# Local attention blocks: another order of the last query tile's work on TensorE, one copy on VectorE, and projections in other banks

### What does this kernel compute?

```python
def _layer(x, wqkv, qs, ksc, wo, lg, lb, w1, b1, w2, b2):
    b, n, _ = x.shape
    h = shift_token(x)
    q, k, v = jnp.split(h @ wqkv, 3, axis=-1)
    ...
    q = l2norm(q) * qs
    k = l2norm(k) * ksc
    q, k = rotary_xpos(q, k)
    o = local_attention(q, k, v)      # softmax over two windows of 64 keys
    o = o.transpose(0, 2, 1, 3).reshape(b, n, INNER)
    x = x + o @ wo
    h = shift_token(x)
    mu = h.mean(-1, keepdims=True)
    var = h.var(-1, keepdims=True)
    h = (h - mu) / jnp.sqrt(var + 1e-05) * lg + lb
    h = h @ w1 + b1
    a, g = jnp.split(h, 2, axis=-1)
    h = a * jax.nn.gelu(g, approximate=False)
    return x + h @ w2 + b2
```

### What was edited?

In both blocks TensorE's list after the weighing of tile 0 is put in another order, and the lists of ScalarE and VectorE accordingly. VectorE now copies the turned probabilities of tile 1 (a new semaphore `p_copied_1`), the projections of the four tiles go to banks 5, 4, 5 and 3, the mask's matmuls in `score` come ahead of the wait for the copied queries and keys, and both halves of the gated part are handled side by side.

```diff
...
     IDLE = 5
     TURN, STAT, WIDE, THIRD = (7, 1), (6, 0), (4, 2), (5, 3)
     DOWN = (4, 5, 2, 3)
+    RES = (5, 4, 5, OUT)
     part = lambda c: slice(HALF * (c % 2), HALF * (c % 2) + HALF)
     own = lambda h: slice(HALF * h, HALF * h + HALF)
     value_at = lambda h, c: ps[0:HCH[c][1], STAT[h] if c < 2 else TURN[h], part(c)]
...
                 if t == 1:
                     pe.wait_ge(s.product, 3 * NT)
                     pe.wait_ge(s.squared, NT - 1)
-                elif t:
-                    pe.wait_ge(s.p_copied, t - 1)
-                pe.wait_ge(s.q_copied, t + 1)
-                pe.wait_ge(s.k_copied, t + 1)
+                elif t == 2:
+                    pe.wait_ge(s.p_copied, 1)
+                elif t == 3:
+                    pe.wait_ge(s.p_copied_1, 1)
+                else:
+                    pe.wait_ge(s.q_copied, 1)
+                    pe.wait_ge(s.k_copied, 1)
                 for a in range(2):
 
                     head = slice(64 * a, 64 * a + 64)
...
                             pe.matmul(ps[64 * half:64 * half + 64, SC(t) + a, :], m.eye_two[head, 0:64],
                                       m.mask[head, 1 - half:2 - half, :].to_broadcast([64, 4, P]), start=True,
                                       stop=False, skip_group_check=True)
+                pe.wait_ge(s.q_copied, t + 1)
+                pe.wait_ge(s.k_copied, t + 1)
                 for c in range(4):
                     for a in range(2):
                         for half in range(2):
...
                     pe.wait_ge(s.o_scaled, t)
                 if t == NT - 1:
                     pe.wait_ge(s.copied_half, 1)
+                elif t == 1:
+                    pe.wait_ge(s.p_copied_1, 1)
                 else:
-                    pe.wait_ge(s.p_copied, t + 1)
+                    pe.wait_ge(s.p_copied, t // 2 + 1)
                 for a in range(2):
                     if a and t == NT - 1:
-                        pe.wait_ge(s.p_copied, t + 1)
+                        pe.wait_ge(s.p_copied, NT - 1)
                     for c in range(4):
                         head = slice((2 * c + a) * HD1, (2 * c + a + 1) * HD1)
                         for half, values in enumerate((past, v)):
...
             def turn_out(t):
                 pe.wait_ge(s.o_scaled, t + 1)
                 if t:
-                    pe.wait_ge(s.res_done, t)
+                    pe.wait_ge(s.o_copied, t)
                 for c in range(4):
                     last = pe.transpose(ps[:, OUT, tile(c)], o[:, t % 2, tile(c)], m.ident[:])
                 last.then_inc(s.o_turned, 1)
 
             def project_out(t):
                 pe.wait_ge(s.o_copied, t + 1)
+                if t == 0:
+                    pe.wait_ge(s.p_copied, 2)
+                elif t == 2:
+                    pe.wait_ge(s.res_done, 1)
                 for c in range(4):
-                    last = pe.matmul(ps[:, OUT, 0:P], oT[:, c, tile(t)], w.wo[:, c, :], start=c == 0, stop=c == 3)
+                    last = pe.matmul(ps[:, RES[t], 0:P], oT[:, c, tile(t)], w.wo[:, c, :], start=c == 0, stop=c == 3)
                 last.then_inc(s.res_ready, 1)
 
             def turn_y(h):
...
             turn_qk(2)
             weigh(0)
             score(2)
+            turn_probs(1)
             turn_out(0)
-            turn_probs(1)
-            project_out(0)
             turn_qk(3)
-            weigh(1)
             turn_probs(2)
             score(3)
+            weigh(1)
+            project_out(0)
+            weigh(2)
             turn_out(1)
+            turn_probs(3)
+            turn_out(2)
             project_out(1)
-            weigh(2)
+            weigh(3)
+            project_out(2)
+            turn_out(3)
             turn_y(0)
             shift_stats(0)
-            turn_out(2)
-            turn_probs(3)
-            project_out(2)
-            weigh(3)
+            project_out(3)
             gates(0, 0)
+            turn_y(1)
             gates(0, 1)
-            turn_out(3)
+            shift_stats(1)
+            pe.wait_ge(s.res_done, NT - 1)
             gates(0, 2)
             spread(0)
-            project_out(3)
-            values(0, 0)
-            turn_y(1)
-            values(0, 1)
-            shift_stats(1)
-            values(0, 2)
-            for c in range(len(HCH)):
-                gates(1, c)
+            gates(1, 0)
             spread(1)
-            for c in range(len(HCH)):
-                down(0, c)
-            for c in range(len(HCH)):
-                values(1, c)
-            for c in range(len(HCH)):
-                down(1, c)
+            gates(1, 1)
+            gates(1, 2)
+            for h in range(2):
+                for c in range(len(HCH)):
+                    values(h, c)
+            for h in range(2):
+                for c in range(len(HCH)):
+                    down(h, c)
             keep_warm(m, pe, STAT[1], WARM_DOWN)
 
         @block.scalar
...
             copy_qk(2)
             exponential(1)
             exponential(2)
-            copy_probs(1)
             copy_qk(3)
             copy_probs(2)
             exponential(3)
-            copy_f(0)
+            copy_probs(3)
             if first:
                 act.wait_ge(s.tables, 1)
             act.activation(scratch[:], scratch[:], ACT.Gelu).then_inc(s.tables, 1)
-            copy_probs(3)
+            copy_f(0)
+            copy_f(1)
             copy_spread(0)
-            copy_f(1)
-            for c in range(len(HCH)):
-                gelu(0, c)
             copy_spread(1)
-            for c in range(len(HCH)):
-                gelu(1, c)
+            for h in range(2):
+                for c in range(len(HCH)):
+                    gelu(h, c)
             if not last_layer:
                 act.wait_ge(s.tables, 2)
                 act.activation(scratch[:], scratch[:], ACT.Exp).then_inc(s.tables, 1)
...
                     dve.tensor_tensor(heads(swap[:, t % 2, j, :])[:, :, :, to], src[:, :, :, fro], swapped,
                                       ALU.mult).then_inc(s.product, 1)
 
+            def copy_probs(t):
+                dve.wait_ge(s.p_turned, t + 1)
+                dve.tensor_copy(pT[:, t % 2, :, :, :].rearrange("p a c k -> p (a c k)"),
+                                ps[:, SC(t):SC(t) + 2, :].rearrange("p a c -> p (a c)")).then_inc(s.p_copied_1, 1)
+
             def copy_out(t):
                 dve.wait_ge(s.o_turned, t + 1)
                 dve.tensor_copy(oT[:, :, tile(t)], ps[:, OUT, :].rearrange("p (c k) -> p c k",
...
 
             def residual(t):
                 dve.wait_ge(s.res_ready, t + 1)
-                dve.tensor_tensor(y[:, t, :], y[:, t, :], ps[:, OUT, 0:P], ALU.add).then_inc(s.res_done, 1)
+                dve.tensor_tensor(y[:, t, :], y[:, t, :], ps[:, RES[t], 0:P], ALU.add).then_inc(s.res_done, 1)
 
             def statistics(t):
 
...
             denominators(0)
             maxima(2)
             scale_out(0)
+            copy_probs(1)
+            copy_out(0)
             denominators(1)
-            copy_out(0)
             denominators(2)
+            maxima(3)
+            scale_out(1)
             residual(0)
-            scale_out(1)
+            scale_out(2)
+            copy_out(1)
+            denominators(3)
+            copy_out(2)
+            residual(1)
             statistics(0)
-            maxima(3)
-            copy_out(1)
-            residual(1)
             statistics(1)
-            scale_out(2)
+            scale_out(3)
+            residual(2)
+            copy_out(3)
+            statistics(2)
             variance(0)
-            copy_out(2)
-            denominators(3)
-            residual(2)
-            statistics(2)
-            scale_out(3)
-            copy_out(3)
-            scale_in(0)
             residual(3)
             statistics(3)
+            variance(1)
+            dve.wait_ge(s.roots, NT)
+            scale_in(0)
             scale_gates(0, 0)
-            variance(1)
             scale_gates(0, 1)
-            for c in range(len(HCH)):
-                hidden(0, c)
-            dve.wait_ge(s.roots, NT)
             scale_in(1)
             scale_gates(1, 0)
             scale_gates(1, 1)
+            for c in range(len(HCH)):
+                hidden(0, c)
+            for c in range(len(HCH)):
+                hidden(1, c)
             result(0)
             result(1)
             if last_layer:
                 norm.stats_of(dve, chain, lambda t: y[:, t, :], range(2), ready=(s.y_done, 1))
-            for c in range(len(HCH)):
-                hidden(1, c)
             result(2)
             result(3)
             if last_layer:
```

More of the change, by code:

```diff
@@ L723, in local_block @@
      s.down_ready, s.y_done, s.normal, s.x_done, s.set_pool, s.set_dve, s.tables, s.z_done, s.bias_done,
-     s.exp_half, s.turned_half, s.copied_half, s.f_measured, s.f_rooted) = phase.new(
+     s.exp_half, s.turned_half, s.copied_half, s.p_copied_1, s.f_measured, s.f_rooted) = phase.new(
```

(2 more changed lines are left out.)

### What does the profiler show before the change?

How to read it: one execution, slowest core, us unless ns; L and a number is a source line. 1 busy time by engine, 2 the same in 40 slices (tenths; PEclk the granted TensorE clock), 3 DMA queues, 4 the chain that set the end, 5 groups by cost and what they waited for, 6 DMA issues and landing times. The chain is left out here.

```text
span 331.1 us, 8010 instructions; the slowest of 8 cores (328.1 to 331.1 us)
## 1 busy us (share of the span) xinstructions
PE 277.0 (84%) x3238; PEld 216.5 (65%) x3238; DVE 195.8 (59%) x505; ACT 150.2 (45%) x307; POOL 98.9 (30%) x146
## 2 busy tenths in 40 slices
PE   5899999999859877799998778997998966872892
PEld 5767667766544566698844566985887856761842
DVE  5397667721258996366578984666779510133634
ACT  2778667665325477452443884532245321201120
POOL 6811647661023564011025560111142200000201
PEclk9999999999998867778888868888685795555797
DMA  4778751000002200000013000000000000000001
GB/s 109 202 186 217 182 170 64 2 3 2 0 1 65 48 0 3 1 2 2 0 31 81 3 2 0 2 2 0 2 2 2 0 4 4 6 4 2 1 2 32
DMA packets 11157, 11.91 MB, mean 36 GB/s; under 512 B 4976, under 2 KB 7920, under 8 KB 11120
## 3 DMA queue, kind: packets, MB, share of 16 engines
q1 hardware_dynamic: 10832, 11.13, 13.0%
q10 hardware_dynamic: 288, 0.26, 0.3%
HBM read 8.77 MB, written 0.26 MB: 27 GB/s over the span
## 5 line engine op out<-in xcount | busy, mean ns | idle before, releaser
L622 DVE TENSOR_REDUCE a_negm<-ps 128x2 f32<-128x1024 f32 x32 | 38.0, 1220 | 14.0 <-PE ps L327 13.8
L508 ACT ACTIVATE a_prob<-ps 128x512 f32<-128x512 f32 x64 | 34.1, 604 | 9.2 <-PE ps L349 9.2
L194 PE MATMUL ps<-ident 128*128 128x128 f32 x166 | 27.7, 330 | 9.7 <-DMA ident<-in_ident 4.1
L194 PEld LDWEIGHTS ps<-ident 128*128 128x128 f32 x166 | 26.3, 243 | 11.1 <-issue 5.3
L349 PE MATMUL ps<-a_qx,a_kz 128*128 128x256 f32 x128 | 25.5, 305 | 1.9 <-ACT a_prob L508 1.5
L1036 ACT ACTIVATE b_prob<-ps,b_low_scaled,b_root 128x128 f32<-128x128 f32 x64 | 23.3, 481 | 6.3 <-DVE b_low_scaled L1186 6.3
L349 PEld LDWEIGHTS ps<-a_qx,a_kz 128*128 128x128 f32 x128 | 19.8, 189 | 7.0 <-ACT a_prob L508 4.0
L1117 POOL TENSOR_TENSOR b_rot<-b_rot,b_swap 128x1024 f32<-128x1024 f32 x8 | 18.9, 2362 | 17.3 <-DVE b_swap L1167 17.3
L327 PE MATMUL ps<-a_kz,a_qg 128*128 128x512 f32 x64 | 22.1, 426 | 0.5 <-DVE a_kz L652 0.4
L355 PE MATMUL ps<-a_prob,a_va 128*32 128x256 f32 x256 | 17.9, 385 | 0.0
L791 PE MATMUL ps<-b_wqkv,b_h_in 128*128 128x512 f32 x32 | 17.3, 680 | 0.0
(11 more groups left out here) (367 smaller groups left out, 663.2 us busy)
## 6 DMA issues: line engine op xcount, KB each, us to landing
b_past<-b_v SPq DMA_DIRECT2D x14, 128.0 KB, 2.3
b_wqkv<-in_b_wqkv SPq DMA_DIRECT2D x2, 768.0 KB, 8.4
c_w_taps<-in_c_taps SPq DMA_DIRECT2D x1, 768.0 KB, 4.4
b_w<-in_b_w SPq DMA_DIRECT2D x2, 341.0 KB, 7.2
b_wo<-in_b_wo SPq DMA_DIRECT2D x2, 256.0 KB, 7.1
b_direct<-in_b_direct SPq DMA_DIRECT2D x2, 256.0 KB, 7.2
b_swap<-in_b_swap SPq DMA_DIRECT2D x2, 256.0 KB, 7.3
a_kz<-a_kg SPq DMA_DIRECT2D x8, 64.0 KB, 2.0
```

Source lines behind the costliest of these rows:

```text
L194: pe.matmul(m.ps[:, bank, at:at + P], m.ident[:], m.ident[:], start=True, stop=True)
L508: act.activation(prob[:, q % 3, j, :], ps[:, EX + exp_item(e) % 3, :], ACT.Exp).then_inc(s.act_served, 1)
L622: dve.tensor_reduce(negm[:, g, qt, j:j + 2], ps[:, bank:bank + 2, :], AX.X, ALU.max, negate=True).then_inc(s.dve_served, 1)
```

### How fast was the old version?

| what | value |
|---|---|
| time, median of 3 runs | 333.5 us (332.96 to 334.08) |
| profiled execution: its time, its span on the slowest core | 333.13 us, 331.1 us |
| mean granted clock of TensorE, by core | 0.813 to 0.823 |
| busy share: TensorE, VectorE, ScalarE, GpSimd | 84%, 59%, 45%, 30% |
| first block: tile 2's maximum starts, tile 3's, last sums start | 125.97, 138.09, 162.49 us |
| second block: the same | 192.52, 203.98, 227.23 us |

### Faster or slower?

The kernel now needs 2.3% less time.

The changed kernel takes 326.24 us (median of 5 runs, 325.12 to 326.87), the kernel before 333.51 (332.96 to 334.08): a ratio of 0.977, 95% interval 0.9753 to 0.9788, 7.3 us less. The profiled execution has spans of 319.7 to 323.5 us on the eight cores, against 328.1 to 331.1.

A forecast was written before the change was run, and what follows sets the result against it. No engine is full in the local blocks; a chain hopping between engines, late at tile 3's scores, sets the end. Terms 4.9 + 4.2 + 1.8 + 0.6 = 11.5 us, 9 kept, gave 324.5 us, from 321 to 329.

The forecast's parts named there:

- 4.9 + 4.2 = 9.1 us: Tile 3's row maximum, first and second block: comes 4.9 and some 4.2 us earlier once tile 3 is turned and scored first.
- the sum: First block, tile 3's maximum: 130.35 + 2 x 0.60 + 1.29 + about 0.4 of hand-overs gives 133.2 instead of 138.09.
- 1.8 + 0.6 = 2.4 us: Behind tile 3's maximum: first block falls from 25.0, second from 23.8, to about 23.2 us; gains 1.8 and 0.6.
- The walk through the new order: Behind tile 3's maximum, either block: following the new order gives about 23.2 us, an estimate.
- The reserve: Of 11.5 us only 9 kept, for VectorE's extra copy and strict order, and hand-overs counted as in the before trace.
- The four terms: Both blocks, up to and behind tile 3's maximum: 4.9 + 4.2 + 1.8 + 0.6 = 11.5 us.
- The way to the other side: Behind tile 3's maximum: serial tail, TensorE's clock falls, each tail over 6 us longer, 336 us; chance of slower 0.03.

### Why was the prediction right, and where its terms were off?

The forecast was 324.5 us with a range of 321 to 329, and 326.24 was measured. The main cause is the one that it named: TensorE turns and scores tile 3 ahead of weighing and projection. The distance from tile 2's row maximum to tile 3's, here called the front, fell from 11.84 to 7.99 us in the first block and from 11.47 to 8.05 in the second (means of eight cores), 7.27 us together, where the time fell by 7.3. With this front part kept and the gated part put back into its old order the kernel took 326.76 us; with the new gated order alone, behind the old front, 339.07 against 334.29. What follows tile 3's maximum, to the end of the block's last sums, is called the back.

**The front, said to give 4.9 + 4.2 = 9.1 us, gave 7.27.** The direction was right, the size was off, for a step that the sum left out: tile 3's operands come from GpSimd, and on most cores they come later after tile 2's maximum than on the one core that the forecast read. In the changed kernel on core 0 they are ready at 127.62 + 1.04 = 128.66 us, 4.05 after tile 2's maximum at 124.61, and TensorE stands still for 1.25 us ahead of their turns; on core 1 they are ready at 126.75 + 1.04 = 127.79, 3.04 after the maximum at 124.75. GpSimd's row on core 0, from the timeline of the kernel after, and then core 1's with the turns that it released:

```profile
127.62 1.04 POOL L1133 TENSOR_TENSOR b_rot<-b_rot,b_root 128x512 f32<-128x512 f32 x1
```

```profile
126.75 1.04 POOL L1133 TENSOR_TENSOR b_rot<-b_rot,b_root 128x512 f32<-128x512 f32 x1
...
127.84 1.27 PE L812 MATMUL ps<-ident,b_rot 128*128 128x128 f32 x8 [0.26 <-POOL b_rot L1133]
```

Three of the sixteen fronts have GpSimd that early and take 7.41 to 7.43 us, close to the 7.3 that the sum had; the other thirteen take 8.14 to 8.21. That is 1.2 of the 1.8 us that were missing. The forecast read core 5 of the kernel before, where VectorE had waited 1.70 us for tile 2's scores (0.63 on core 3), so that GpSimd looked early beside a late maximum. That core's first front, 12.12 us, is also 0.28 above the mean of 11.84.

**The hidden part of the front: the clock.** The forecast used the clock only as the way to a slower kernel. It was a part of the gain. Before, on core 3, TensorE waited 2.24 us ahead of tile 0's output and was then granted 0.68 and 0.50 (1.2 of 2.4 GHz), so that eight turns took 1.92 us instead of 1.27. Its rows and windows there, in the kernel before (columns: the window, its length, busy time of TensorE, its weight loads, VectorE, ScalarE and GpSimd, granted clock):

```profile
126.58 0.78 PE L882 MATMUL ps<-ident,b_o 128*128 128x128 f32 x4 [2.24 <-DVE b_o L1204]
127.15 1.92 PE L852 MATMUL ps<-ident,b_prob 128*128 128x128 f32 x8
```

```profile
124.00:126.00 2.00, 0.34 (x12) 0.06 (x4) 1.50 (x3) 1.10 (x5) 1.42 (x8) 0.81 0.01 4
126.00:128.00 2.00, 1.42 (x8) 1.43 (x9) 1.97 (x4) 2.00 (x6) 1.59 (x6) 0.68 0.00 0
128.00:130.00 2.00, 2.00 (x12) 2.00 (x11) 1.55 (x2) 1.76 (x4) 0.52 (x1) 0.50 0.00 0
```

What it cost can be read off the kernel before itself. On its core 7 the granted clock is 0.81 from 126 to 138 us, and the first front is 10.94 us instead of the mean of 11.84. With tile 1's probabilities turned ahead of tile 0's output, and nothing else changed, all eight cores have that front (10.96 in the mean, and 10.59 instead of 11.47 in the second block). So about 0.9 us a block of the old front was the clock. The changed kernel's first front has no such fall on the cores read, 0 and 1. Of the fronts' 7.3 us some 1.8 are thus the clock and 5.5 the order, an estimate. In the kernel before, the exchange alone gave nothing in time, 333.83 against 334.29: the backs gave 0.5 and 0.7 back, as on some cores the clock then fell at the next long wait.

The opposite exchange in the changed kernel, tile 0's output first, took 328.87 us and made each front 1.1 us longer. Here the clock is only about half: where no turn was slow the front still took 8.6 us, because VectorE got tile 1's probabilities 2 us later and then reached tile 3's maximum with no pause. Its strict order, for which the forecast had kept something back, is a real limit once its copy comes late.

**The back, said to give 1.8 + 0.6 = 2.4 us, gave 0.38 and took 0.14.** This is the step that failed. The walk through the new order came to 23.2 us; 24.29 and 23.95 were measured. The forecast gives no steps of that walk, so which link it had too short stays open. What stands at the end of the back is this, in TensorE's timeline of the kernel after, core 1:

```profile
149.60 3.33 PE L936 MATMUL ps<-b_h_scaled,b_w_folded 128*128 128x256 f32 x12
152.75 3.37 PE L945 MATMUL ps<-b_w,b_sq 128*128 128x128 f32 x24
```

The values of both halves and the projections down now stand in one block of 6.5 us with no gap in it, and the last sums follow its end; the gates of both halves stand ahead of it. Before, the values of half 0 stood between the other steps, and its projection down between the gates and the values of half 1. Also, the back of core 5 that the forecast measured against (24.96) was stretched by the low clock, as its projection shows, which takes 2.08 us (1.36 on core 3), while four cores had 23.8; the promised 1.8 rested in part on that:

```profile
140.17 2.08 PE L888 MATMUL ps<-b_wo,b_oT 128*128 128x128 f32 x8 [1.90 <-DVE b_oT L1172]
```

**The reserve.** The four terms made 11.5 us, and 7.3 came: 4.2 too much. 2.5 us had been held back for VectorE's extra copy and its strict order. The copy costs nothing that can be measured: with ScalarE doing it again the kernel took 325.49 us, with the changed kernel at 326.24 and the ranges overlapping. VectorE's order did not bind either: it stands still for 1.44 us ahead of tile 3's maximum on core 0, for 0.73 on core 1. So the reserve was spent on other things, the late GpSimd and the full TensorE, and that the forecast came within 1.7 us is in part luck.

**The way to the other side** was that the tail turns serial and TensorE's clock falls in it, 336 us. That did not happen here: on both cores whose windows were read, 0 and 1, TensorE is busy for 1.8 us or more of every 2 from 132 to 156 us, and the granted clock stays at 0.81. It is what happens when the new gated order stands behind the old front: there core 0 was granted 0.50 to 0.64 from 138 to 146 us and the kernel took 339.07 us.

Not tried alone: the mask's matmuls ahead of the wait. On core 0 of the changed kernel they begin at 130.98, behind the turns of tile 2, when the key copy has already ended (130.63), so there they did not wait either way.

### What carries over to other kernels?

When a chain hops over engines, look for the first link that is ready and stands in line behind work nobody waits for; bringing it forward is worth what the trace shows between its inputs and its start, down to the next input, here GpSimd's. Put work that is ready into a long wait of TensorE: the wait can cost twice, once as time and once in the clock afterwards, and if another long wait stays, the clock can fall there instead. After an exchange on one engine, look at the list of the engine that it feeds: here VectorE's list became the limit when its copy came 2 us later. Read such distances on all cores before subtracting them; one core's delay can look like a gain to be had.

### What was not expected of the hardware?

On the cores read first, a single wait of 2.2 us was followed within a few microseconds by a granted clock of 0.50: on core 3 of the kernel before, and on core 0 of the changed kernel with tile 0's output turned first again. Waits of 0.75, 0.21 and 1.25 us with work between them were not. But the same wait does not always do it. On core 7 of the kernel before, TensorE's rows are these, and the clock is 0.81 in every window of 2 us from 126 to 140:

```profile
128.11 0.75 PE L882 MATMUL ps<-ident,b_o 128*128 128x128 f32 x4 [2.21 <-DVE b_o L1204]
128.68 1.22 PE L852 MATMUL ps<-ident,b_prob 128*128 128x128 f32 x8
```

A wait of 1.90 us ahead of tile 1's projection went both ways too: on core 3 of the kernel before the clock stayed at 0.81, on core 3 of the kernel before with tile 1's probabilities turned first it fell to 0.52. So what a wait costs in clock was no property of that wait alone, and what decides it stays open here. At 0.50 the eight 128x128 f32 turns take 1.97 us and at 0.81 1.27 us. Whether a core is hit also differs: in the kernel before, the first block's back is between 23.80 and 26.14 us on cores that run the same program, and in the changed kernel, between 24.28 and 24.31.
